# Attention applied two slots behind its transposes; projection and feed-forward passes spread over four slots

### What does this kernel compute?

```python
h = softmax(table, axis=1)[ids]                     # 4 x 1024 x 512
# attention, 16 heads of 32, causal, without a mask of its own
n = layernorm(h)
q, k, v = (heads(n @ W.T) for W in (Wq, Wk, Wv))
attn = softmax(where(causal, -inf, q @ k.T / sqrt(32)))
h = h + merge(attn @ v) @ Wp.T
# feed-forward with a ternary weight
scale = mean(abs(weight))
w = clip(round(weight / (scale + 1e-10)), -1, 1) * scale
h = h + layernorm(h) @ w.T + bias
```

### What was edited?

The copy of a unit has one slot more before the unit is multiplied by the values: transposes stay at lag 3, the attention goes from lag 4 to lag 5. The special case that placed unit 1's transposes ahead of the loop body is dropped. Per tile the 12 projection passes go as 6 and 6 where they went as 4 and 8, and the 8 feed-forward passes as 4 and 4 over two slots where one slot had them all. The second division moves by a slot, and the output is one slot later, in the slot in which the turn of two tiles on is issued.

```diff
-    LT, LA = 3, 4
-    O_AT = (LA + UNITS - 1, LA + UNITS)
-    OT_AT = O_AT[1] + 2
+    LT, LA = 3, 5
+    O_AT = (LA + UNITS - 2, LA + UNITS)
+    OT_AT = O_AT[1] + 1
     OL_AT = OT_AT + 1
-    H_AT = {OL_AT + 1: range(0, 4), OL_AT + 2: range(4, 12)}
+    H_AT = {OL_AT + 1: range(0, 6), OL_AT + 2: range(6, 12)}
...
-    Y_AT = {XL_AT + 2: range(0, 8)}
+    Y_AT = {XL_AT + 2: range(0, 4), XL_AT + 3: range(4, 8)}
     B_AT = ST_AT
-    OUT_AT = XL_AT + 3
+    OUT_AT = XL_AT + 4
...
                 if n == LA:
                     place_values()
-                    for step in range(STEPS):
-                        transpose(0, 1, step)
                 for step in range(STEPS):
                     if (u := unit_at(n, LA)) is not None:
                         attend(*u, step)
-                    if (u := unit_at(n, LT)) is not None and n != LA:
+                    if (u := unit_at(n, LT)) is not None:
                         transpose(*u, step)
```

### What did one profiled run look like?

How to read it: one execution, slowest core, us unless ns; L and a number is a source line. 1 busy time by engine, 2 the same in 40 slices (tenths; PEclk the granted TensorE clock), 3 DMA queues, 4 the chain that set the end, 5 groups by cost and what they waited for, 6 DMA issues and landing times.

```text
span 544.2 us, 10068 instructions
## 1 busy us (share of the span) xinstructions
PE 461.9 (85%) x3223; PEld 360.6 (66%) x3223; DVE 370.9 (68%) x1525; ACT 321.5 (59%) x820; POOL 133.8 (25%) x157
## 2 busy tenths in 40 slices
PE   3965988988888888888898888888888888888885
PEld 2845877767666666666676676667666667666652
DVE  5543656777777777878777777777777777777653
ACT  5462365566666666666666666666666666666620
POOL 2131100322222222222222222222222222222211
PEclk9995556799999999999999999999999999999998
DMA  8694222233334444443334443333334444441001
GB/s 293 227 306 178 64 101 103 73 114 128 133 136 141 142 141 140 141 142 123 134 127 141 141 139 127 120 119 122 126 131 142 142 140 141 142 141 40 25 34 39
DMA packets 16285, 71.28 MB, mean 131 GB/s; under 512 B 1842, under 2 KB 1874, under 8 KB 12226
## 3 DMA queue, kind: packets, MB, share of 16 engines
q0 software_dynamic: 7520, 52.43, 28.7%
q1 hardware_dynamic: 8714, 18.21, 9.9%
HBM read 58.29 MB, written 12.35 MB: 130 GB/s over the span
## 4 chain that ended last, share of the span: by engine, by line
issue 61%; POOL 21%; PE 13%; DVE 3%; ACT 1%; DMA 1%; POOLq 0%; SPq 0%; DVEq 0%
POOL wq L321 8%; POOL wq L286 5%; POOL rows L281 5%; PE av L791 3%; POOL rstd L325 3%; PE av L694 3%; PE ring L768 2%; PE av L750 2%; PE tl L816 1%; ACT WT L387 1%; DMA tbl<-table 1%; DVE rows L577 1%; PE tl L670 0%; PE ring L718 0%; PE tl L750 0%
## 5 line engine op out<-in xcount | busy, mean ns | idle before, releaser
L791 PEld LDWEIGHTS av<-v_blk,WT 128*128 128x128 f32 x1408 | 230.5, 204 | 122.7 <-ACT WT L387 106.0
L791 PE MATMUL av<-v_blk,WT 128*128 128x66 f32 (+1 forms) x1408 | 241.0, 267 | 54.5 <-ACT WT L387 52.4
L387 ACT COPY WT<-ring 128x512 f32<-128x512 f32 x192 | 102.3, 533 | 176.7 <-PE ring L768 175.3
L768 PE MATMUL ring<-ident,rows 128*128 128x128 f32 x672 | 197.9, 297 | 0.0
L816 PE MATMUL tl<-packed,parts 128*128 128x512 f16 x640 | 195.2, 384 | 2.3 <-DVE parts L646 1.4
L394 ACT ACTIVATE rows<-rows,nb 128x168 f32<-128x168 f32 x512 | 188.0, 430 | 11.3 <-DVE nb L577 11.3
L577 DVE CUSTOM_DVE_ANT_0 rows<-rows,lcount,neg_one 128x168 f32<-128x168 f32 x512 | 174.2, 387 | 10.7 <-DMA rows<-quad_rows,ids_col 10.7
L768 PEld LDWEIGHTS ring<-ident,rows 128*128 128x128 f32 x672 | 138.2, 206 | 10.9 <-ACT rows L394 0.3
L612 DVE TENSOR_TENSOR parts<-tl,parts 128x512 f16<-128x512 f32 x32 | 22.1, 691 | 91.3 <-ACT parts L409 91.3
L816 PEld LDWEIGHTS tl<-packed,parts 128*128 128x128 f16 x640 | 71.9, 113 | 17.6 <-issue 1.6
L321 POOL TENSOR_TENSOR wq<-wv,bias_b 128x512 f32<-128x512 f32 x32 | 42.7, 1333 | 164.5 <-DVE wv L622 154.4
(11 more groups left out here) (109 smaller groups left out, 236.2 us busy)
## 6 DMA issues: line engine op xcount, KB each, us to landing
out<-wv SPq DMA_DIRECT2D x32, 256.0 KB, 2.2
quad_rows<-by_id SPq DMA_DIRECT2D x4, 441.0 KB
score_rows<-by_id SPq DMA_DIRECT2D x1, 1764.0 KB
wk<-wk_t SPq DMA_DIRECT2D x1, 1024.0 KB, 6.3
wq<-wq_t SPq DMA_DIRECT2D x1, 1024.0 KB, 8.5
wv<-wv_t SPq DMA_DIRECT2D x1, 1024.0 KB, 10.7
wp<-wp_t SPq DMA_DIRECT2D x1, 1024.0 KB, 12.9
wf<-wf_t SPq DMA_DIRECT2D x1, 1024.0 KB, 14.5
```

The costliest lines, as they stand in the source:

```text
L387: nc.scalar.copy(WT[:, m % NWT, 0:nblk, :], ring[m % NRING][:, 0:nblk * P].rearrange("p (a i) -> p a i", i=P)).then_inc(s_ring_out, 1)
L768: mm = nc.tensor.transpose(ring[m % NRING][:, step * P:step * P + P], rows[:, t % NROW, k * P:k * P + P], ident[:])
L791: mm = nc.tensor.matmul(av[b][:, at:at + V1 * (1 + two)], WT[:, m % NWT, step, :], v_blk[:, k // UB, k % UB, :, :].rearrange("p s d -> p ( ...
```

### How fast was the old version?

| what | value |
|---|---|
| median of the timed runs | 546.2 us |
| the profiled execution, its own time | 546.02 us |
| its span | 544.2 us |
| PE (TensorE matmul) busy | 461.9 us, 85% |
| DVE (VectorE) busy | 370.9 us, 68% |
| ACT (ScalarE) busy | 321.5 us, 59% |
| POOL (GpSimd) busy | 133.8 us, 25% |
| from 300 to 400 us: PE, DVE, ACT busy | 88.54, 71.55, 64.61 us |
| mean granted clock of PE there | 1.00 of full speed |
| VectorE, counts added (L577) | x512, 387 ns each |
| VectorE, division by the sum (L605) | x64, 425 ns each |
| ScalarE, copy of a ring bank (L387) | x192, 533 ns each |

### Faster or slower?

Faster: a run takes 12.6% less time than it did.

The kernel after takes 477.06 us (476.36 to 477.59 in 4 runs) against 546.24 us for the kernel before on the same chip, a ratio of 0.8737 with a 95% interval of 0.8721 to 0.8752: 69.2 us less.

What follows compares the result with a forecast made beforehand. TensorE was taken to bound the steady state, stopped by ScalarE's copy. Saving 1.9 to 2.1 us on some 28 tiles, 53 to 59 us, less some 3 us for a first and last slot, gave 493 us, range 480 to 516.

Steps and rivals of the forecast that it cites:

- The cause: TensorE's waits for ScalarE's copy of the just transposed bank, 52.4 us in 149 waits, go with a whole slot for the copy.
- The gain per tile: TensorE's steady state: 2.4 us a tile from slot ends, less new waits; 14.36 us becomes 12.2 to 12.5, 1.9 to 2.1 saved.
- Its reading of a slot end: At TensorE's slot ends: 0.24 us idle shown, but the next matmul could come some 0.4 us earlier; 0.8 us at the fifth.
- a first and a last slot more: At the run's two ends: added slots cost some 3 us, taken off the 53 to 59 us saved on some 28 tiles.
- The new waits: VectorE's 4.8 us from projection's end to output must fit TensorE's about 5 us before the turn two tiles on; only just fits.
- The wait for the low half: At the first projection pass, which comes nearer to the low half that it needs: perhaps 0.3 us.
- The way to the other side: At the turn: output a whole 2.4 us slot late every tile, gain gone, 549 us; chance of slower 0.05.

### Why was the prediction wrong in its range and right in its cause?

**The cause held.** The kernel became 69.2 us faster because the matmuls by the values no longer wait for ScalarE's copy of the bank that TensorE has just transposed. That wait was 52.4 us in 149 places and is gone. With the longer lag as the only change (the second division's slot and the dropped special case go with it) the kernel took 469.2 us. With everything but the longer lag it took 555.3 us. One more copy of 0.16 us per slot cost 32.9 us at the old lag (one run) and about 7 us at the new one.

**The gain per tile was nearly right, in part by luck.** The prediction said that more than the shown idle time would come back, 2.4 us per tile against 1.64 us shown, less some 0.3 to 0.5 us in new waits: 12.2 to 12.5 us per tile. In the middle of the run a tile takes 12.11 us, from 14.36. Its reading of a slot end (0.24 us idle shown, 0.4 us lost) is what the trace shows up to the next matmul: the four turns and that matmul are 0.44 us apart now and were 0.84 us apart. But the transpose behind it was late by another 0.1 us, so that such a slot end cost 0.50 us. The one new wait in a tile is also larger than forecast: in the trace after, the turn that waits, at 300.86 us, starts 0.81 us after the start of the transpose ahead of it, and the turn at 302.69 us, which does not wait, 0.14 us after that of its own, so the wait costs 0.67 us. The waits for the copy therefore cost an estimated 2.9 us per tile, the 2.25 us that came back and this 0.67 us. The prediction had both sides too small, and the two misses partly cancel. The Trainium skill, "Perfetto Trace Analysis", section "Summary: the profiler window per engine type", says that the end of a TensorE instruction is an estimate and that the propagation of its semaphore is hidden. In this case the idle times counted from such ends came to 1.64 us per tile, less than the 2.25 us that came back.

**The step that failed is the start.** The prediction was 493 us, 480 to 516, and the kernel took 477.1 us. The prediction counted 28 tiles and took off "some 3 us for a first and a last slot more". The kernel gained 10.0 us before the first tile's sum instead (92.6 to 82.6 us), lost nothing behind the last one (12.1 and 12.0 us), and the 31 tile distances between gained 59.5 us, just above the 53 to 59 us forecast. A last slot did cost something, 2.5 us in the last of these distances (10.08 against 7.57 us), and that is already within the 59.5 us. So 13 of the 16 us by which 493 us was too high lie in the term for the first and last slot, and some 3 us in the tiles. Had the start been read in the trace like the middle, the sum would have been near 480 us. The longer lag alone brings the early start: with it as the only change the first sum comes at 81.2 us, and with everything but the longer lag at 92.5 us. The wait for the copy stood in front of almost every slot of the first tile too, 0.68 us shown, as these rows of the kernel before show (TensorE's timeline; the turn at 82.51 ends the first tile's attention):

```profile
62.55 0.64 PE L791 MATMUL av<-v_blk,WT 128*128 128x33 f32 x2 [0.68 <-ACT WT L387]
...
66.16 0.64 PE L791 MATMUL av<-v_blk,WT 128*128 128x33 f32 x2 [0.68 <-ACT WT L387]
...
79.78 0.64 PE L791 MATMUL av<-v_blk,WT 128*128 128x33 f32 x2 [0.67 <-ACT WT L387]
...
82.51 1.06 PE L801 MATMUL tl<-ident,wk 128*128 128x128 f32 x4
```

The kernel after reaches the same turn at 74.25 us, 8.3 us earlier. Six such waits, 4.1 us of shown idle time, stand between 62 us and that turn; another part is that one unit of multiplications by the values is done behind the turn instead of ahead of it. How the rest of the 8.3 us divides is open. The other 1.8 us were gained between the turn and the sum. Before the change that stretch held one more wait of 0.68 us for the copy, after it one of 0.40 us for the low half, and the clock differs there. The granted clock of TensorE is at 0.50, the level of 1.2 GHz, up to 90 us before and up to about 75 us after, so that the first projection passes run at the higher of its two levels, 2.4 GHz, after the change. Ahead of the rise the engine was idle 0.68 us at nearly every slot end before, and almost without a pause after. The Trainium skill, "TensorE: Matmul & The Clock Gate", section "What's actually happening", says that the clock is set by how busy the engine has been lately; the order of events agrees, but no run here changed the clock by itself.

**The new waits were right in kind, one was mis-sized.** The prediction put VectorE's chain from the projection's end to the output at 4.8 us and TensorE's work until the turn that waits for it at 5 us, so that it "only just fits". VectorE's chain measured 4.75 us. But VectorE began it 0.26 us after the end of the last projection pass (307.81 us), still busy with the head of scores ahead of it, and TensorE's work from that end to the end of its last transpose (312.44 us) was 4.63 us. With 0.15 us from the end of the output to the turn, the turn waits 0.53 us per tile in the middle of the run (0.26 + 4.75 + 0.15 - 4.63), and 19.1 us in all. The wait for the low half, forecast at 0.3 us per tile, shrank instead to 2.8 us in all. With the longer lag and the earlier output it is 12.8 us, and only one turn waits, 1.3 us near the end; with the later output as the one further change it falls to 3.3 us and the turn's wait is 16.1 us. That the turn's wait gives the low half its time is argued from this, not tested by itself. The sums of the two waits differ by 8 us (19.1 + 2.8 against 12.8 + 1.3), about the 6 to 8 us by which the full change is behind the longer lag alone. With the later output added to the longer lag, and nothing else, the kernel took 477.1 us, the time of the full change.

**The way to the other side did not come.** It asked for the output to be late by a whole slot of 2.4 us in every tile; the turn waits 0.5 us, and 2.5 us once, near the end.

### What carries over to other kernels?

An idle gap at nearly every slot end, put down to the copy of what the engine itself has just made, was here a lag of one slot too little: a whole slot more between producer and consumer took it away here with no buffer added. When an engine has such gaps from the first slot on, count them from there, and not only in the steady middle; here the start held 10 of 70 us. If a change moves several constants at once, run the one that removes the named wait alone: the rest may cost, as the later output did with 6 to 8 us.

### What did the runs show of the hardware?

A slot end with 0.24 us of idle time shown cost TensorE 0.40 us up to the next matmul, because without the wait that matmul starts before the modelled end of the one ahead of it: turns issued at 302.69 us end at 303.29 us by the record, and the next matmul starts at 303.13 us. Up to the transpose behind that matmul it cost 0.50 us. In this kernel the shown idle time of these waits is less than what they cost.

Work placed behind the last transpose of a slot hid part of the copy here: with two passes of 0.22 us there, or four turns, the wait was 0.24 us, with one pass 0.46 us, and with none 0.68 us.
